# Head logits of a causal attention: bf16 parts through memory, against fp32 matmuls of nine rows in row groups of TensorE

### What is the reference?

```python
def _L0_attn_ref(x, Wq, Wk, Wv, Wo):          # x: (16, 512, 128), float32
    q = (x @ Wq.T).reshape(B, T, H, Dh).transpose(0, 2, 1, 3)     # H = 16, Dh = 8
    k = (x @ Wk.T).reshape(B, T, H, Dh).transpose(0, 2, 1, 3)
    v = (x @ Wv.T).reshape(B, T, H, Dh).transpose(0, 2, 1, 3)
    logits = jnp.einsum('bhqd,bhkd->bhqk', q, k) * Dh ** (-0.5)
    logits = jnp.where(causal_mask, neg, logits)
    attn = _softmax(logits, axis=-1)                              # minus the row's maximum
    out = jnp.einsum('bhqk,bhkd->bhqd', attn, v)
    return out.transpose(0, 2, 1, 3).reshape(B, T, D) @ Wo.T

x = x + 0.5 * _L0_ffn_ref(_layernorm(x), ...)
x = x + _L0_attn_ref(_layernorm(x), ...)
x = x + 0.5 * _L0_ffn_ref(_layernorm(x), ...)
```

### What was edited?

q and k stay on chip. The weights of q and k are transposed into a padded layout (`wide_wT`): a head has nine of 32 rows, one for the maximum and eight for its values, four heads under one another. One fp32 matmul for each group of four heads makes these rows directly; k's first row of each head becomes one by a bias in the copy. A logit block is then an fp32 matmul of nine rows, in the row group (32 rows of TensorE) in which its head lies. Heads j, j + 1 of a group of four are made in turn, in two banks. The causal mask on the products is two short bf16 matmuls with large numbers (128 and 64 columns), in the same row groups. The negated maxima are transposed in fp32 and sent by DMA into the rows 0, 32, 64 and 96. Four single banks are handed out by the scheduler to all steps, in place of two for `exp`, one for `pv` and one for the rest. A mask step takes a block of one to four groups of heads.

```diff
-ROWS = PARTS * PARTS * DH
+ROW = P // HG
+ROWS = 1 + DH
...
-        q_stack = sb("q_stack", [P, TILES, H, P], bf16)
-        k_stack = sb("k_stack", [P, TILES, H, P], bf16)
+        q_stack = sb("q_stack", [P, TILES, NG, P])
+        k_stack = sb("k_stack", [P, TILES, NG, P])
...
-                if step == "save":
...
-                elif step == "load":
...
-                    sp.dma_start(q_stack[ROWS:ROWS + PARTS, n], max_T[:, n, :]).then_inc(max_rows[n], 16)
+                    sp.dma_start(q_stack[0:P:ROW, n], max_T[:, n, :]).then_inc(max_rows[n], 16)
...
-                elif step == "b_qk":
...
-                elif step in ("b_m1", "b_m2"):
...
+                elif step in ("b_q", "b_k"):
+                    s = ("b_q", "b_k").index(step)
...
+                    for g in range(NG):
+                        last = mm(bank[:, cols(g)], wide_wT[:, s, HG * g:HG * (g + 1)].rearrange("p j r -> p (j r)"),
+                                  zT[:, n, :], start=(g == 0))
...
                 elif step == "products":
...
-                        for j, h in enumerate(heads):
-                            mm(top[:, j * width:(j + 1) * width].rearrange("p (i t) -> p i t", t=P), q_stack[:, i, h, :],
-                               k_stack[:, keys.start:keys.stop, h, :], start=(j == 0))
-                        by_tile = top.rearrange("p (h i t) -> p h i t", h=len(heads), t=P)
-                        last = mm(by_tile[:, :, len(keys) - 1, :], ident_bf[:], causal[:, 0:len(heads), :], start=False)
+                    halves = [TOP[ring % TOP_UNITS][:, 512 * m:512 * (m + 1)] for m in range(BANKS_EACH)]
+                    for o, g in enumerate(groups):
+                        for m in range(BANKS_EACH):
+                            r = rows(j0 + m, ROWS)
+                            mm(halves[m][:, o * width:(o + 1) * width].rearrange("p (i t) -> p i t", t=P),
+                               q_stack[r, i, g, :], k_stack[r, keys.start:keys.stop, g, :], start=(o == 0))
+                        for m in range(BANKS_EACH):
+                            r = rows(j0 + m, ROW)
+                            mm(halves[m][:, (o + 1) * width - P:(o + 1) * width], later_q[r, HALF:], later_k[r], start=False)
+                        for m in range(BANKS_EACH):
+                            r = rows(j0 + m, ROW)
+                            last = mm(halves[m][:, (o + 1) * width - HALF:(o + 1) * width], later_q[r, 0:P], later_k[r, 0:HALF],
+                                      start=False)
...
                 elif step == "scores":
...
-                    for j, h in enumerate(heads):
-                        for m, key in enumerate(keys):
-                            last = mm(EXP[ring % EXP_BANKS][:, cols(j * len(keys) + m)], k_stack[:, key, h, :],
-                                      q_stack[:, i, h, :], start=(j == m == 0))
-                    last.then_inc(done("scores", n), 1)
+                    if u % 2:
...
+                        pair = [(j - 1, bank_of("scores", (i, u - 1))), (j, bank)]
+                        for o, g in enumerate(groups):
+                            for m, key in enumerate(keys):
+                                for row, half in pair:
+                                    r = rows(row, ROWS)
+                                    last = mm(half[:, cols(o * len(keys) + m)], k_stack[r, key, g, :], q_stack[r, i, g, :],
+                                              start=(o == m == 0))
+                        last.then_inc(done("scores", n), 2)
```

More of the change, by code:

```diff
@@ L99, in steps_of, with block_groups, blocks, step @@
         return [(step, n) for step, n in self.items if self.engine(step, n) == engine]
-    def bank_heads(self, tile):
+    def block_groups(self, tile):
         return max(1, 4 // (tile % self.per_batch + 1))
+    def blocks(self, tile):
+        return NG // self.block_groups(tile)
     def units(self, tile):
-        return H // self.bank_heads(tile)
+        return HG * self.blocks(tile)
     def top_units(self, tile):
         return self.units(tile) // BANKS_EACH
-    def step(self, name, n, engine, time, after=(), bank=None, use=None, least=0.0):
-        self.nodes[name, n] = dict(engine=engine, time=time, after=list(after), bank=bank, use=use, least=least,
-                                   turn=None, urgent=0.0)
+    def step(self, name, n, engine, time, after=(), use=None, held=None, least=0.0, mode="full"):
+        self.nodes[name, n] = dict(engine=engine, time=time, after=list(after), use=use, held=held, least=least,
+                                   turn=None, urgent=0.0, mode=mode, bank=None)
         return name, n
-    def chain(self, steps, n, size, bank, after, least=0.0):
+    def chain(self, steps, n, size, after, least=0.0):
+        held = None
         for name, engine, fixed, each, use in steps:
-            after = [self.step(name, n, engine, fixed + each * size, after, bank, use, least)]
+            after = [self.step(name, n, engine, fixed + each * size, after, use, held if use == FREE else None, least)]
+            if use == TAKE:
+                held = after[0]
         return after
@@ L158, in describe @@
             last = [self.step("bias_row", n, "ACT", 0.22, last)]
+        last = []
+        for n in range(LATER_STEPS):
+            last = [self.step("later", n, "Pool", 0.35, last)]
+        later = [self.step("spread", 0, "SP", 2.3, last)]
         for c, (i0, n) in enumerate(self.first):
             steps = self.normalised(FIRST, c not in FIRST_ON_ACT)
-            self.chain(steps, c, n, FIRST_BANKS[c], [], X_AT[c])
+            self.chain(steps, c, n, [], X_AT[c])
             for name, *_ in steps:
@@ L165, in describe @@
             self.also("a_y", c, *weights, ("bias_row", PARTS - 1))
-            self.also("b_qk", c, ("wT_copy", 0))
             for i in range(i0, i0 + n):
-                for part in range(1 + PARTS):
-                    self.step("load", (i, part), "SP", 0.65, [("save", c)])
+                self.chain(HEADS[:2], i, 1, [("b_zT_copy", c), ("wT_copy", 0)])
+                self.chain(HEADS[2:], i, 1, [("b_zT_copy", c), ("wT_copy", 0)])
+                for name, *_ in HEADS:
+                    self.nodes[name, i]["urgent"] = URGENT[c]
@@ L170, in describe @@
             zeros = self.step("values_zero", c, "ACT", 0.52 * n, [], least=VALUES_AT)
             ones = self.step("values_one", c, "Pool", 0.15, [zeros])
-            self.chain(VALUES, c, n, FIRST_BANKS[c], [("b_p3", c), ones])
-        tops, exps, groups = [], [], []
+            self.chain(VALUES, c, n, [("b_zT_copy", c), ("wT_copy", 1), ones])
+        tops, exps, slots = [], [], []
         for order, i in enumerate(self.attention):
             t = i % self.per_batch
-            heads, width = self.bank_heads(i), (t + 1) * P
-            cols = heads * width
+            groups, width = self.block_groups(i), (t + 1) * P
+            cols = groups * width
@@ L178, in describe @@
             for u in range(self.top_units(i)):
[L179 to L184, removed]
@@ L185, in describe @@
-            last = [self.step("maxT", i, "PE", 0.08, last, "misc", TAKE)]
-            last = [self.step("maxT_copy", i, "ACT", 0.27, last, "misc", FREE)]
+                ready = later + [("b_q_copy", i)] + [("b_k_copy", key) for key in range(i - t, i + 1)]
+                ready += tops[-TOP_UNITS:][:1] * (len(tops) >= TOP_UNITS)
+                made = self.step("products", (i, u), "PE", 0.1 + 0.00085 * cols, ready, mode="rows")
+                tops.append(self.step("top", (i, u), "DVE", 0.13 + BANKS_EACH * cols / 960, [made]))
@@ L187, in describe @@
+            last = [self.step("maxT", i, "PE", 0.12, [tops[-1]], TAKE)]
+            last = [self.step("maxT_copy", i, "ACT", 0.27, last, FREE, last[0])]
             last = [self.step("max_rows", i, "SP", 0.76, last)]
-            per_group = self.units(i) // NG
-            for g in range(NG):
-                for u in range(per_group * g, per_group * (g + 1)):
+            pv_taken = None
+            for b in range(self.blocks(i)):
+                for u in range(HG * b, HG * (b + 1)):
                     ready = last + exps[-EXP_BANKS:][:1] * (len(exps) >= EXP_BANKS)
[L192 to L203, removed]
@@ L204, in describe @@
-            ready = [groups[-1]]
+                    made = self.step("scores", (i, u), "PE", 0.0011 * cols * (u % 2), ready, TAKE, mode="rows")
+                    if u % 2 == 0:
+                        continue
+                    pairs = [("scores", (i, u - 1)), made]
+                    for half in (u - 1, u):
+                        ready = [made]
+                        if half == HG * b and len(slots) >= SLOTS:
+                            ready.append(slots[-SLOTS])
+                        exps.append(self.step("exp", (i, half), "ACT", 0.17 + cols / 1200, ready, FREE, pairs[half - u + 1]))
@@ L205, in describe @@
```

(106 more changed lines are left out.)

260 lines of the change are left out of this document (112 added, 148 removed).

### What did one profiled run look like?

One profiled execution on the slowest core, in us unless ns is written; L12 is line 12 of the kernel. 1 busy time (PEld: TensorE's weight loads), 2 busy tenths in 40 slices (PEclk: granted clock), 3 DMA queues, 4 the chain that ended last, 5 costly groups with the idle time before them and its releaser, 6 DMA issues.

```text
span 152.9 us, 4396 instructions; the slowest of 8 cores (149.2 to 152.9 us)
## 1 busy us (share of the span) xinstructions
PE 107.9 (71%) x1379; PEld 75.7 (50%) x1379; DVE 99.6 (65%) x269; ACT 78.7 (51%) x173; POOL 45.8 (30%) x119
## 2 busy tenths in 40 slices
PE   0021378488855937999999999999798787955232
PEld 0010246255544625665877777777576565733021
DVE  4799996800991852489985967896835770226870
ACT  3773327444315525538555767676778968620010
POOL 7662222400207201511313132353434212602200
PEclk9999999758999997799999999999999999995555
DMA  2588888645464663226400000000000000110001
GB/s 39 144 195 173 171 173 169 129 134 174 107 193 117 174 155 94 76 43 185 119 2 10 3 0 8 4 0 4 5 8 2 4 2 4 34 39 0 17 0 51
DMA packets 12278, 11.33 MB, mean 74 GB/s; under 512 B 7504, under 2 KB 10320, under 8 KB 12256
## 3 DMA queue, kind: packets, MB, share of 16 engines
q1 hardware_dynamic: 11968, 11.05, 29.3%
q10 hardware_dynamic: 288, 0.00, 0.1%
HBM read 5.64 MB, written 2.10 MB: 51 GB/s over the span
## 4 chain that ended last, share of the span: by engine, by line
PE 51%; issue 12%; DVE 9%; DMA 8%; ACT 7%; SPq 7%; POOL 2%; POOLq 1%; ACTq 0%; DVEq 0%
PE exp L835 16%; PE pv L835 12%; PE top L835 12%; PE misc L835 6%; SPq L471 4%; DMA q_stack<-max_T 3%; ACT probs L634 3%; PE misc L975 3%; DMA qk_scratch<-qk_parts 3%; DMA delta<-L_ffn_delta_w 2%; SPq L466 2%; ACT qk_parts L565 1%; PE misc L983 1%; POOL b_rstd L528 1%; ACT zT L565 1%
## 5 line engine op out<-in xcount | busy, mean ns | idle before, releaser
L812 DVE TENSOR_REDUCE neg_max<-top 128x2 f32<-128x768 f32 (+3 forms) x44 | 47.6, 1122 | 21.4 <-PE top L835 21.2
L634 ACT ACTIVATE probs<-exp 128x512 f32<-128x512 f32 (+1 forms) x88 | 45.2, 557 | 23.1 <-PE exp L835 22.6
L835 PE MATMUL exp<-q_stack,k_stack 128*128 128x128 bf16 x320 | 29.3, 223 | 9.5 <-DMA q_stack<-max_T 6.3
L543 POOL TENSOR_SCALAR_AFFINE_SELECT probs<-probs 128x512 f32<-128x512 f32 x32 | 20.1, 636 | 48.7 <-ACT probs L634 48.6
L835 PEld LDWEIGHTS exp<-q_stack,k_stack 128*128 128x128 bf16 x320 | 19.7, 98 | 19.0 <-issue 16.8
L835 PE MATMUL top<-k_stack,q_stack 128*128 128x512 bf16 (+3 forms) x128 | 27.4, 302 | 1.0 <-DMA k_stack<-qk_scratch 0.7
L835 PE MATMUL pv<-probs,values 128*32 128x128 f32 x640 | 23.1, 278 | 1.1 <-POOL probs L543 0.7
L835 PE MATMUL top<-causal,ident_bf 128*128 128x128 bf16 (+2 forms) x88 | 21.6, 246 | 0.0
L835 PEld LDWEIGHTS pv<-probs,values 128*32 128x32 f32 x640 | 16.2, 111 | 4.8 <-issue 3.1
L835 PEld LDWEIGHTS top<-k_stack,q_stack 128*128 128x128 bf16 x128 | 11.4, 98 | 8.2 <-issue 3.2
L835 PEld LDWEIGHTS top<-causal,ident_bf 128*128 128x128 bf16 x88 | 8.7, 98 | 0.4
(11 more groups left out here) (125 smaller groups left out, 159.6 us busy)
## 6 DMA issues: line engine op xcount, KB each, us to landing
q_stack<-qk_scratch SPq DMA_DIRECT2D x8, 288.0 KB
k_stack<-qk_scratch SPq DMA_DIRECT2D x24, 96.0 KB
q_stack<-q_stack SPq DMA_DIRECT2D x1, 1344.0 KB
k_stack<-k_stack SPq DMA_DIRECT2D x1, 1344.0 KB
qk_scratch<-qk_parts SPq DMA_DIRECT2D x3, 384.0 KB, 3.9
x_in<-L_attn_x SPq DMA_DIRECT2D x3, 128.0 KB, 2.9
qk_scratch<-qk_parts SPq DMA_DIRECT2D x2, 192.0 KB, 4.6
out<-x_in SPq DMA_DIRECT2D x3, 128.0 KB, 1.8
```

Source lines behind the costliest of these rows:

```text
L543: G.affine_select(out=own, in_=own, compare_op=ALU.is_ge, fill=0.0, base=0, pattern=[[0, HG], [1, P]], channel_multiplier=-1).then_inc(don ...
L634: nc.scalar.activation(probs[:, group % GROUPS_KEPT, start:start + width], EXP[scores.index(n) % len(EXP)][:, 0:width], ACT.Exp, scale=SCALE)\
L812: V.tensor_reduce(neg_max[:, i, heads[0]:heads[0] + BANKS_EACH * len(heads)], by_bank[:, :, 0:len(heads) * width].rearrange("p b (h k) -> ...
L835: return nc.tensor.matmul(out, lhsT, rhs, start=start, stop=True, skip_group_check=True)
```

### How long did it take before?

| | before |
|---|---|
| time, median of 3 (lowest to highest) | 155.15 us (154.70 to 156.18) |
| span of the profiled execution, slowest core (all cores) | 152.9 us (149.2 to 152.9) |
| busy: PE, PE weight loads | 107.9, 75.7 us |
| busy: DVE, ACT, POOL | 99.6, 78.7, 45.8 us |
| DMA | 11.33 MB in 12,278 packets |
| mean granted TensorE clock, slowest core | 0.918 |

### Faster or slower?

Run time went up by 75.3%.

The changed kernel takes 270.97 us (median of 4, 270.73 to 271.50) against 154.93 us (153.61 to 156.18). The ratio is 1.753, with a 95% interval from 1.744 to 1.762. The span of the profiled execution is 269.9 us on the slowest core, 262.1 us on the fastest. An execution can also fall into a slower state; times here are medians of all executions, and ratios are of the undisturbed ones alone.

A forecast was written before the change was run, and what follows sets the result against it. It took q and k's way through memory to bound the kernel until about 58 us, then TensorE until 130 us. 155 + 22 of TensorE work - 16 of idle time and shorter work gave 161 us; predicted 160, range 146 to 177.

The forecast's parts named there:

- every term was priced at full clock: TensorE matmuls: a bf16 column costs 0.41 ns by the old kernel's rows, the price used for scores and products.
- Four passes: fp32 matmuls on TensorE: recorded twice, each record two passes, so four in all; scores or products 67 us each alone.
- Two row groups at once: Scores and products in fp32: with two row groups fully overlapped, 34 us each, +17 for each, +34 together.
- the new masks: Causal masking of products: full-height causal matmuls were listed as going; no cost was listed for their replacements.
- Twenty us taken back for overlap of neighbouring pairs: TensorE logit matmuls: where neighbouring pairs lie in other row groups, 20 us come off +42, leaving +22.
- Attention can start some 25 us earlier: Start of attention: some 25 us earlier once save, loads and fills go, though every queued matmul remains.
- the 13 us of the forecast: Projections of q and k into padded rows: 64 fp32 matmuls of 0.21 us, 13 us for about 5 before, +8.
- The strongest way to the other side: Row groups overlap nearly four deep, scores and products cost no more than bf16: 145 us; faster by over 1% given 0.3.

### Why was the prediction wrong?

The prediction was 160 us (146 to 177), slower with a chance of 0.63. The direction was right and the size was not: the kernel lost 116 us where 5 were forecast. Most of the loss came from something that the forecast did not have, so the direction is in good part luck.

**The step that failed: every term was priced at full clock.** The forecast took 0.41 ns a column from the old kernel's rows, where the clock was 1.00, and carried it over to matmuls that fill nine rows of the array. No term and no rival of the prediction had the clock in it. The changed kernel runs with mean clocks of 0.603 to 0.616, against 0.905 to 0.927 for the old one. The logit matmuls read only nine rows of the array, and with them the clock stayed at its lower level: that is the main cause of the outcome, and it is shown from three sides. The old kernel, with its bf16 logit matmuls cut to nine rows and nothing added, went from 154.4 to 211.1 us at a clock of 0.50 in its attention. The changed kernel, with its logit matmuls over 32 rows, 23 of them zeros, went from 271.0 to 223.8 us. With all 128 rows, and so no overlap of row groups left, it had a clock of 0.97 to 0.98 and took 269.4 us: its logit matmuls no longer ran side by side, and still it was no slower than the changed kernel.

The Trainium skill (TensorE: Matmul & The Clock Gate, Part 1: The HAM clock gate) says that the gate is set by how busy the engine has been recently. By that rule, read as time in which matmuls run, the clock of the changed kernel should have stayed at 2.4 GHz. The trace does not agree: busy 20.00 of 20.00 us at a granted clock of 0.50, three stretches in a row.

How much of the 116 us is the clock? With 32 rows and whole-array matmuls added ahead of each pair of scores the clock was 0.94 to 0.97 and the time 222.3 us; the added work held the engine for 44 x 0.54 = 24 us. That puts the change at full clock at about 198 us. The run with 32 rows and nothing added puts it near 190 us: one of its cores spent 49 us at the lower level and took 199.8 us, another 96 us and 221.9 us, so each us there cost 0.47 us; with only 25 us there, as in the old kernel, that comes to a span of 188 us. So roughly 73 to 81 us are the clock and 35 to 43 us the rest. Both are estimates. By either, the change at full clock would still have come out above the forecast's upper end of 177 us, so the clock is not the only step that failed.

**Four passes: right.** The forecast read from the old rows that an fp32 matmul takes four passes. Alone, with all 128 rows and at full clock, a score matmul took 238 ns, against the 210 ns that four passes of 128 columns at 0.41 ns make.

**Two row groups at once: near for products, short for scores.** The forecast put 34 us for 320 score blocks, 106 ns each. In a short stretch in which the changed kernel had its full clock they took 136 ns (start us, us, instruction):

```profile
58.15 1.16 PE L830 MATMUL bank<-q_stack,k_stack 9*128 9x128 f32 x16
59.24 0.44 PE L877 MATMUL bank<-ident,z 128*128 128x128 f32 x2
```

Eight blocks are 59.24 - 58.15 = 1.09 us. With 32 rows and the full clock they took 1.09 us as well. That makes 44 us in all, against 62 ns a block and 20 us before. The old kernel's rows (start us, us, instruction):

```profile
84.68 0.61 PE L835 MATMUL exp<-q_stack,k_stack 128*128 128x128 bf16 x8
85.18 0.32 PE L835 MATMUL top<-k_stack,q_stack 128*128 128x384 bf16 x1
...
87.77 1.08 PE L835 MATMUL pv<-probs,values 128*32 128x128 f32 x32
88.78 0.40 PE L835 MATMUL exp<-q_stack,k_stack 128*128 128x128 bf16 x4
```

Eight blocks took 0.50 us from start to start, and sixteen pv matmuls 1.01 us. In the changed kernel the same sixteen take this:

```profile
100.62 1.94 PE L830 MATMUL bank<-probs,values 128*32 128x128 f32 x32
102.49 0.38 PE L926 MATMUL bank<-ident,neg_max 128*16 128x128 f32 x1
```

1.87 us, 1.85 times as long for untouched work. With the clock on top, a score block costs 249 ns, so 320 of them went from 20 to 80 us: 24 us by fp32 and 36 us by the clock. Two heads of products over 512 keys cost 0.96 us in fp32 at full clock, near the 0.85 us of the forecast; with their masks 1.14 us, and 2.17 us as the kernel runs. The forecast put the new masks at nothing; 0.18 us for each of 64 pairs are 12 us, where the old ones took 0.06 us a head, 7 to 8 us for 128.

**Twenty us taken back for overlap of neighbouring pairs: seldom there.** Four row groups at once do occur: four heads of 384 keys took 0.75 us, 3.4 deep. By their start times, about one product matmul in eight started together with three others of its kind, and one in eight together with two scores. A pair of scores has two row groups and is followed mostly by pv, in column groups. What this overlap was worth in all was not measured.

**Attention can start some 25 us earlier: it did not.** The chain of waits passed through the loads and the max rows at 52.74 us, and the forecast seems to have read the start off it. A chain shows what ended last, not when the first work began. First and last starts of the logit matmuls, before and then after (durations ns min/median/max, first and last start us):

```profile
L835 PE MATMUL exp<-q_stack,k_stack x320: 215/219/312, 47.1 to 132.1; 128*128 128x128 bf16 x160
L835 PE MATMUL top<-k_stack,q_stack x128: 216/303/524, 36.8 to 105.9; 128*128 128x128 bf16 x32, 128*128 128x256 bf16 x32, 128*128 128x384 bf16 x32, 128*128 128x512 bf16 x32
```

```profile
L830 PE MATMUL bank<-q_stack,k_stack x640: 270/416/579, 48.7 to 247.6; 9*128 9x128 f32 x160
L830 PE MATMUL top<-k_stack,q_stack x256: 270/694/1217, 30.5 to 167.8; 9*128 9x128 f32 x32, 9*128 9x256 f32 x32, 9*128 9x384 f32 x32, 9*128 9x512 f32 x32
```

Products began 6.3 us earlier and scores 1.6 us later. In the 18 us between the two TensorE hardly waited: its products and their masks filled most of them, and from 37.4 us the clock was at its lower level. The projections into padded rows took 3.8 us for 16 matmuls at full clock, so 15 us for 64 of them, near the 13 us of the forecast.

**The strongest way to the other side, four row groups deep at bf16's price:** the depth was reached in places, the price never. Even with q and k in bf16 the changed program took 182.6 to 185.8 us.

What stays open: how the 35 to 43 us beside the clock divide. The rows at full clock explain it in size (24 us for scores; about as much for products with their masks, (1.14 - 0.55) us for each of 40 such pairs of 512 columns, where the old kernel needed 66.81 - 66.26 = 0.55 us; about 10 us for projections, 15 against the 5 that the forecast had for the old ones; together 58 us, less idle time filled), but no run held fp32's price and the new order apart at full clock. The old kernel's rows for two such heads with their masks:

```profile
66.26 0.39 PE L835 MATMUL top<-k_stack,q_stack 128*128 128x512 bf16 x1
66.48 0.22 PE L835 MATMUL top<-causal,ident_bf 128*128 128x128 bf16 x1
66.54 0.38 PE L835 MATMUL top<-k_stack,q_stack 128*128 128x512 bf16 x1
...
66.81 0.61 PE L975 MATMUL misc<-ident,o_T 128*128 128x128 f32 x4
```

What bf16 with a full clock would give was not tried.

### What carries over to other kernels?

Price a TensorE step by columns, passes, overlap, and the clock that it will itself earn: a queue of matmuls of nine rows ran at 1.2 GHz with the engine never idle, and drew everything among it down, also fp32 pv matmuls that nobody had touched. When a rewrite packs small contractions into row groups, look for an unchanged instruction in both traces first; if its mean time has grown (278 to 419 ns here), the clock is part of the story, and not only the new instructions. Reading more rows than needed, as zeros, cost no array time at full clock (1.09 us for eight score matmuls with 9 rows and with 32) and gave 47 of 271 us back, but it did not hold the clock to the end: the cores still spent 49 to 96 us at the lower level.

### What did the runs show of the hardware?

- In these runs the granted clock went with the rows that the logit matmuls read, not with the busy share alone: 0.50 with TensorE busy 12.00 of 12 us in matmuls of nine rows (and fp32 pv), 1.00 for the same instructions with 128 rows, also where it was busy only 4.86 of 6 us.
- Rows that hold only zeros helped as well: 32 rows, 23 of them zeros, raised the clock of the cores from 0.60 to 0.62 up to 0.78 to 0.88.
- Full-array matmuls strewn in (two of 512 columns for each pair of scores) raised it to 0.94 to 0.97, though their moving operand was all ones.
- With 32 rows, fp32 products kept 1.00 and bf16 products had 0.50 to 0.53. TensorE was also less busy with the latter (16.91 against 19.77 of 20 us), and the two are not parted.
- Cores with the same program in one execution differ in when their clock falls, and their spans with it: 199.8 us at 0.877, 221.9 us at 0.783.
- Four fp32 matmuls of 384 columns in four row groups took 0.75 us, 3.4 times as fast as one after another would be.
